# Relative-position attention with table rows that carry their own constants, read back in groups of 32 rows

## The chip, the core and the metric

The kernel runs on one core of one Trainium2 chip. The core has TensorE (matrix products), VectorE, ScalarE and GpSimd (element-wise work), SyncE (which issues transfers here) and 16 DMA engines that move data between DRAM and the on-chip memory of 128 partitions. In the profile they are PE (PEld is TensorE's weight load), DVE, ACT, POOL, SP and DMA. The metric is the device time of one execution, in microseconds; less is better.

## What is computed

One transformer layer on 16 sequences of 512 tokens of 256 values: a modulated layer norm, attention with 16 heads of 16 values, and a mixture of 32 experts. The change concerns the attention, whose scores have two terms that depend on the distance of the two tokens:

```python
rel = jnp.arange(t)[None, :] - jnp.arange(t)[:, None]
rel_pos = jnp.clip(rel + ATT_SPAN, 0, 2 * ATT_SPAN - 1)          # ATT_SPAN = 128
p2c_pos = jnp.clip(-rel + ATT_SPAN, 0, 2 * ATT_SPAN - 1)
scores = jnp.einsum('bhqd,bhkd->bhqk', Q, K) * scale
c2p = jnp.einsum('bhqd,shd->bhqs', Q, pos_key) * scale           # s: 256 positions
c2p = jnp.take_along_axis(c2p, rel_pos[None, None, :, :], axis=-1)
p2c = jnp.einsum('bhkd,shd->bhks', K, pos_query) * scale
p2c = jnp.take_along_axis(p2c, p2c_pos[None, None, :, :], axis=-1)
scores = scores + c2p + jnp.swapaxes(p2c, -1, -2)
ctx = jnp.einsum('bhqk,bhkd->bhqd', jax.nn.softmax(scores, axis=-1), V)
```

Everything is in fp32. The kernel keeps that precision in places by splitting a number into a rounded part and a rest, both in fp32r, a format that TensorE multiplies faster than fp32.

## The kernel before

The stages run one after the other: setup (which also fills the scratch in DRAM with zeros), qkv (16 sequences; norm, projections, and the stores of `stack` and `vals` to DRAM), attention (256 heads, one per sequence and head number), post (16 sequences; output projection, second norm, routing) and experts. Only attention, the value part of qkv, the context loads of post and the zero filling are touched.

In attention a head has four tiles of 128 queries by 512 keys. Each engine runs its own loop over turns of four heads (HPT), and semaphores connect them. The work of a head, with the lines of the profile:

- SyncE loads `st` (queries and keys with their bias rows, L589) into the lower or upper 64 partitions by the head's parity, and the head pair's table of positions `tab` (L592).
- TensorE makes the tables of both distance terms, `generate` (L823), in two halves: 512 tokens by 256 positions each. VectorE (L758) and ScalarE (L702) copy them to genC and genP, one of four buffers each.
- ScalarE's `write` (L713) stores them to the scratch arrays scrC and scrP in DRAM, with rows 384 apart. SyncE's `shear` (L612) reads them back with a row step of 383, so that each row is shifted by one against the row before it: that turns positions into distances. The wait for the write stands at L605. The read brings a window of 384 per row into CS and PS.
- Where the distance is clipped, the row's end value holds. VectorE's `fill` (L771) writes it to the blocks that lie wholly beyond, and GpSimd's `fix` (L675, L685) adds it in the triangles of the diagonal blocks, after the read has landed.
- TensorE: score (L834; st uses 64 of the 128 rows of the array), transposes of PS added on the same bank (L839, 2 to 4 of them), turn (L848, four transposes of the probabilities), weigh (L876, fp32, value product into b_X). VectorE's `bias` (L783) adds CS and takes the row extreme, ScalarE takes the exponential (L720) and copies the turned probabilities (L728). VectorE copies b_X to cx for a head pair (L811), SyncE stores it to `ctxd` (L617), 17 rows for each head.

The tables are made three heads ahead (AHEAD), scores run six tiles ahead of the value product (LEAD). In SyncE's loop a head's turn is: wait until the head's scores are done, load st and tab of four heads on, read back the tables of three heads on, and for every second head the context stores and the value load.

Of the kernel before, what the change touches and what calls it, by code (L numbers as in the profile page):

```python
# [22 lines left out]
F32 = mybir.dt.float32  # L23
# [13 lines left out]
PITCH = S + SPAN  # L37
WIN = PITCH
# [46 lines left out]
def build_setup(nc, d):  # L85

    with ExitStack() as ctx:
# [45 lines left out]
        def _(sp):  # L133
# [14 lines left out]
            for t in ("scrC", "scrP"):  # L148
                for i in range(d[t].shape[0]):
                    size = d[t].shape[1] - 2 * P  # L150
                    sp.dma_start(d[t][i, 0:size].rearrange("(p n) -> p n", p=P),
                                 zero[:, 0:size // P]).then_inc(zdone, 16)
                    sp.dma_start(d[t][i, size:size + 2 * P].rearrange("(p n) -> p n", p=P),
                                 zero[:, 0:2]).then_inc(zdone, 16)
                    n += 32
# [146 lines left out]
def build_qkv(nc, d):  # L302
# [3 lines left out]
    with ExitStack() as ctx:  # L306
# [20 lines left out]
        v = sb("qk_v", [P, PAIRS, TT, 2, DKS])  # L327
# [10 lines left out]
        hi_ready, lo_ready, v_ready = sem("qk_hi"), sem("qk_lo"), sem("qk_v_ready")  # L338
        stored = sem("qk_stored")
# [5 lines left out]
        def _(sp):  # L345
            credit(sp, [stats, powered, normed, transposed, modulated, split, projected, vprod,
                        hi_ready, lo_ready, v_ready], [stored])
# [14 lines left out]
            with sp.Fori(0, B // 2) as bb:  # L362
                for u in range(2):
# [11 lines left out]
                    sp.dma_start(d["vals"][bass.ds(b, 1)].squeeze(0), v[:, :, :, :, :]  # L375
                                 .rearrange("p h t j e -> p h (t j e)")).then_inc(stored, 16)
# [5 lines left out]
        def _(pool):  # L382
            nc.gpsimd.memset(v[:, :, :, :, :], 1.0).then_inc(v_set, 1)
# [27 lines left out]
        def _(dve):  # L411
# [26 lines left out]
            with dve.Fori(0, B // 2) as bb:  # L438
                for u in range(2):
# [18 lines left out]
                    for t in range(TT):  # L458
                        dve.wait_ge(vprod, at(b * TT + 2 * (t // 2) + 2))
                        nc.vector.tensor_tensor(v[:, :, t, :, 0:DK], p_v[t // 2][:, (t % 2) * D:(t % 2) * D + D]  # L460
                                                .rearrange("p (h j e) -> p h j e", h=PAIRS, j=2),
                                                bv[:, :].rearrange("p (h j e) -> p h j e", h=PAIRS, j=2), ALU.add).then_inc(v_ready, 1)

        @block.tensor
        def _(pe):
# [12 lines left out]
            with pe.Fori(0, B) as b:  # L478
# [11 lines left out]
                pe.wait_ge(v_ready, at(b * TT))  # L490
# [10 lines left out]
def build_attention(nc, d):  # L501
# [4 lines left out]

    with ExitStack() as ctx:
        sb, ps, sem = alloc(nc, ctx)  # L510
        HPT = 4
        TURNS = B * H // HPT
        TILES = HPT * TT
        AHEAD = 3
        LEAD, TLEAD = TT + 2, TT
        ident = sb("at_ident", [P, P])
        tri = sb("at_tri", [P, 2, P])
        ones = sb("at_ones", [P, 2 * P])
        tri_val = sb("at_tri_val", [P, 2, TT - 1, P])

        st = [sb(f"at_st{u}", [P, 2, T], F32R) for u in range(2)]
        tab = [sb(f"at_tab{u}", [P, 2, S], F32R) for u in range(2)]
        val = [sb(f"at_val{u}", [P, TT, 2 * DKS]) for u in range(2)]
        genC = [sb(f"at_genC{i}", [P, TT, S]) for i in range(HPT)]
# [1047 lines left out]
```

## Time and profile before

| | |
|---|---|
| device time, median of 3 runs | 6503.77 us (6496.32 to 6506.06) |
| device time of the profiled execution | 6494.53 us |
| its span (first to last instruction) | 6492.7 us |
| TensorE busy | 5712.6 us, 88% |
| VectorE, ScalarE, GpSimd busy | 50%, 40%, 25% |
| granted TensorE clock, mean | .924 |

By the timeline, setup ends at about 125 us, qkv at 545, attention runs from 550 to 3717, post to 4100, and the experts to the end. The views that are used below: the busy time by stretch gives for each stretch its start and end, its length, the busy time of PE, PEld, DVE, ACT and POOL with the number of instructions, then the TensorE clock that was granted (as a share of full speed), the mean busy share of the 16 DMA engines and what they moved in GB/s. The groups of instructions give line, engine, operation, tiles and shapes, the count, then busy time and mean ns of one, then the idle time just before them and what ended it. The timeline lists runs of instructions in order of time. The waits say which instruction waited for which, with the total, the count and the longest.

### The profile page before, as it was taken

To read this page: it belongs to the slowest core of one execution; us is meant where nothing else is said; L and a number is where in the kernel's file an instruction comes from. 1 tells how busy PE (TensorE), PEld (TensorE's weight loads), DVE (VectorE), ACT (ScalarE), POOL (GpSimd) and SP (SyncE) were. 2 spreads that over 40 slices of the span, in tenths; PEclk is the share of its full clock that TensorE was granted. 3 is DMA by queue.
4 is the path that set the end of the run, shared out by engine and by line. 5 is a ranking of instruction groups with operands and counts; after the bars stand their busy time and mean duration, and the time that the engine had idled before them with its cause. 6 is when DMAs were issued, how large, how long until landed. Compare 5 with 4: busy or idle time off the path is not lost. (4 is left out here: it accounts for less than half of the span.)

```text
span 6492.7 us, 101891 instructions
## 1 busy us (share of the span) xinstructions
PE 5712.6 (88%) x27980; PEld 3856.6 (59%) x27980; DVE 3244.1 (50%) x6637; ACT 2618.5 (40%) x4210; POOL 1648.6 (25%) x1436
## 2 busy tenths in 40 slices
PE   5445899999998999899999866899999999999999
PEld 3433444444444444444444455688888888888888
DVE  3343455444445455445454467455555555555555
ACT  1112444444444444444444411344444434443434
POOL 0002233232232223222322211222222222222222
PEclk7767999999999999999999967899999999999999
DMA  4546787787878778787888733333333333333333
GB/s 107 176 165 211 246 252 245 247 252 247 248 246 247 245 246 249 244 247 246 250 249 249 240 110 115 131 106 120 109 120 120 108 119 107 124 102 123 103 123 108
DMA packets 787840, 1185.49 MB, mean 183 GB/s; under 512 B 46352, under 2 KB 629297, under 8 KB 787692
## 3 DMA queue, kind: packets, MB, share of 16 engines
q1 hardware_dynamic: 513084, 912.41, 44.9%
q10 hardware_dynamic: 274736, 272.86, 12.8%
q8 instruction: 7, 0.11, 0.0%
q14 instruction: 13, 0.11, 0.0%
HBM read 808.88 MB, written 376.25 MB: 183 GB/s over the span
## 5 line engine op out<-in xcount | busy, mean ns | idle before, releaser
L720 ACT ACTIVATE at_probs<-at_scores,at_negmax 128x512 f32<-128x512 f32 x1030 | 743.0, 721 | 1517.6 <-DVE at_negmax L783 1505.2
L783 DVE CUSTOM_DVE_ANT_0 at_scores<-at_bS,at_CS 128x512 f32<-128x512 f32 x1030 | 707.7, 688 | 1152.0 <-PE at_bS L839 1145.6
L876 PE MATMUL at_bX<-at_probsT,at_val 128*32 128x512 f32 (+1 forms) x2048 | 1115.2, 627 | 119.3 <-ACT at_probsT L728 119.2
L1339 POOL TENSOR_TENSOR ex_wlo<-ex_raw,ex_whi 128x768 fp32r<-128x768 f32 x266 | 494.1, 1859 | 1686.4 <-ACT ex_whi L1366 1686.4
L1382 ACT ACTIVATE ex_hidhi<-ex_hid 128x512 fp32r<-128x512 f32 x528 | 333.9, 632 | 1074.0 <-DVE ex_hid L1403 1035.5
L1397 DVE SCALAR_TENSOR_TENSOR ex_gated<-ex_pu,ex_raw,ex_silu 128x512 f32<-128x512 f32 x528 | 396.7, 751 | 702.9 <-ACT ex_silu L1378 542.6
L834 PEld LDWEIGHTS at_bS<-at_st 64*128 64x128 f32 x1030 | 194.8, 189 | 923.3 <-issue 639.1
L685 POOL TENSOR_TENSOR at_CS<-at_CS,at_tri_val 128x384 f32<-128x384 f32 x259 | 259.0, 1000 | 1772.7 <-DMA at_CS<-scrC 1772.7
L848 PE MATMUL at_bT<-at_ident,at_probs 128*128 128x128 f32 x4112 | 640.7, 280 | 0.0
L1443 PE MATMUL ex_po<-ex_whi,ex_hidhi 128*128 128x256 f32 x2112 | 612.4, 290 | 25.8 <-DVE ex_hidlo L1406 23.7
L839 PE MATMUL at_bS<-at_ident,at_PS 128*128 128x128 f32 x3346 | 609.9, 296 | 0.0
L1443 PE MATMUL ex_po<-ex_whi,ex_hidlo 128*128 128x256 f32 x2112 | 600.5, 284 | 0.0
L1443 PE MATMUL ex_po<-ex_wlo,ex_hidhi 128*128 128x256 f32 x2112 | 600.3, 284 | 0.0
L728 ACT ACTIVATE at_probsT<-at_bT 128x512 f32<-128x512 f32 x1028 | 599.4, 583 | 0.0
L1406 DVE TENSOR_TENSOR ex_hidlo<-ex_hid,ex_hidhi 128x512 fp32r<-128x512 f32 x528 | 381.0, 722 | 410.1 <-ACT ex_hidhi L1382 410.1
L834 PE MATMUL at_bS<-at_st 64*128 64x512 f32 x1030 | 528.8, 513 | 6.6 <-POOL at_PS L685 6.6
L839 PEld LDWEIGHTS at_bS<-at_ident,at_PS 128*128 128x128 f32 x3346 | 355.7, 144 | 261.9 <-issue 261.9
L848 PEld LDWEIGHTS at_bT<-at_ident,at_probs 128*128 128x128 f32 x4112 | 505.2, 146 | 0.4 <-issue 0.4
L1443 PEld LDWEIGHTS ex_po<-ex_whi,ex_hidhi 128*128 128x128 f32 x2112 | 404.4, 191 | 102.3 <-issue 65.6
L1403 DVE TENSOR_TENSOR ex_hid<-ex_gated,ex_share 128x512 f32<-128x512 f32 x528 | 449.1, 851 | 18.2
L758 DVE COPY at_genC<-at_bC 128x512 f32<-128x512 f32 x520 | 359.3, 691 | 195.8 <-PE at_bC L823 161.2
L823 PE MATMUL at_bC<-at_tab,at_st 64*128 64x256 f32 x1040 | 275.8, 347 | 174.9 <-DMA at_tab<-tabs 169.3
(169 smaller groups left out, 8950.7 us busy)
## 6 DMA issues: line engine op xcount, KB each, us to landing
at_CS<-scrC SPq DMA_DIRECT2D x259, 768.0 KB, 4.5
at_PS<-scrP SPq DMA_DIRECT2D x259, 768.0 KB, 6.5
ex_share<-wT SPq DMA_DIRECT2D x267, 512.0 KB, 4.3
scrC<-at_genC ACTq DMA_DIRECT2D x260, 512.0 KB, 4.2
scrP<-at_genP ACTq DMA_DIRECT2D x260, 512.0 KB, 5.4
ex_raw<-in_wexp SPq DMA_DIRECT2D x267, 385.0 KB, 3.1
at_st<-stack SPq DMA_DIRECT2D x260, 192.0 KB, 5.8
at_tab<-tabs SPq DMA_DIRECT2D x260, 128.0 KB, 6.5
```

The source lines that it names most:

```text
L720: nc.scalar.activation(probs[t % 2][:, :], scores[t % 2][:, :], ACT.Exp, bias=negmax[:, qb:qb + 1], scale=-1.0).then_inc(exped, 1)
L728: nc.scalar.activation(probsT[n % 2][:, :, qb * P:(qb + 1) * P], b_T[tr % 2][:, :] .rearrange("p (k q) -> p k q", q=P), ACT.Copy).then_inc ...
L783: nc.vector.tensor_tensor_reduce(out=scores[t % 2][:, :], in0=b_S[t % 2][:, :], in1=CS[n % HPT][:, col(qb, 0):col(qb, T)], scale=-SCALE, s ...
L834: nc.tensor.matmul(b_S[t % 2][:, :], st[u][rows, 0, qb * P:(qb + 1) * P], st[u][rows, 1, :], start=True, stop=True)
L839: mm = nc.tensor.matmul(b_S[t % 2][:, kb * P:(kb + 1) * P], PS[n % HPT][:, c:c + P], ident[:, :], start=False, stop=True, is_transpose=Tru ...
L848: mm = nc.tensor.transpose(b_T[tr % 2][:, kb * P:(kb + 1) * P], probs[tr % 2][:, kb * P:(kb + 1) * P], ident[:, :])
L876: nc.tensor.matmul(b_X[n // 2][r:r + rows, :], val[n // 2][:, kb, DKS * (n % 2):DKS * (n % 2) + rows], probsT[n % 2][:, kb, :], start=kb = ...
L1339: nc.gpsimd.tensor_tensor(w_lo[j][:, :], raw[j][:, 0:WCOLS], w_hi[j][:, :].bitcast(F32), ALU.subtract).then_inc(w_split, 1)
L1397: nc.vector.scalar_tensor_tensor(out=gated[h][:, :], in0=p_u[h][:, :], scalar=raw[j][:, WCOLS + 1:WCOLS + 2], in1=silu[h][:, :], op0=ALU.a ...
L1403: nc.vector.tensor_tensor(hid[h][:, :], gated[h][:, :], share[j][:, h * T:(h + 1) * T], ALU.mult).then_inc(steps, 1)
L1406: nc.vector.tensor_tensor(hid_lo[h][:, :], hid[h][:, :], hid_hi[h][:, :].bitcast(F32), ALU.subtract).then_inc(split, 1)
L1443: mm = nc.tensor.matmul(o, x[h][:, s], w[j][:, w0], start=False, stop=True, skip_group_check=True)
```

## The change

Each row of a table now ends in 32 copies of its end value. GpSimd's `edge` writes them into genC (in front) and genP (behind), so a row has 288 values in a pitch of 320. `write` is on SyncE, and `shear` reads groups of 32 rows, each group into its 32 partitions, 32 columns further on than the group before: within a group the shift is less than 32, so the constants at the row's end cover all that the shift uncovers. What lies beyond is constant in whole runs; GpSimd's `fill` writes it (three runs in CS and one in PS), and where a block of PS is wholly constant, TensorE transposes a column that is broadcast. `fix`, VectorE's `fill`, the triangles and `ones` are gone. The scratch has four slots, without a margin.

`tab` is loaded once for all head pairs. st has zeros in the unused half, so that all products use the whole array, for the score, the tables and the value product. The value product is made in two parts: ScalarE's copy rounds the turned probabilities to fp32r (p_hi), VectorE's new `lower` makes the rest (p_lo), and `val` holds the two parts of the values side by side, 34 columns for each head. qkv makes these parts (twelve VectorE operations per sequence in place of four), so `vals` and `ctxd` are twice as large; post loads both parts of the context and adds them on GpSimd (`join`).

The tables are made four heads ahead, scores run seven tiles ahead, and the value product stands in front of the turn. genC and genP have two buffers instead of four: a copy into one waits until the table of two heads before is written to DRAM and its constants are copied (`written`, `filled`). SyncE's first load waits for all memsets (27,936 values per partition; before, for those of st).

```diff
...
-PITCH = S + SPAN
-WIN = PITCH
+EDGE = 32
+GROUPS = P // EDGE
+ROW = S + EDGE
+PITCH = EDGE + S + EDGE
+PSW = 3 * P
+VROWS = 2 * DKS
+CXR = 64 + VROWS
-        HPT = 4
-        AHEAD = 3
-        LEAD, TLEAD = TT + 2, TT
+        HPT = 8
+        RING = 4
+        AHEAD = 4
+        LEAD = 7
+        LAG = 2
...
-                        nc.vector.tensor_tensor(v[:, :, t, :, 0:DK], p_v[t // 2][:, (t % 2) * D:(t % 2) * D + D]
...
+                        nc.vector.tensor_tensor(vf[:, t, :], p_v[t // 2][:, (t % 2) * D:(t % 2) * D + D], bv[:, :],
+                                                ALU.add).then_inc(v_summed, 1)
...
+                        nc.vector.tensor_copy(v[:, :, t, :, 0, 0:DK], vf[:, t, :]
...
+                        nc.vector.tensor_tensor(v[:, :, t, :, 1, 0:DK], vf[:, t, :]
...
-            def shear(m, n):
...
-                    src = bass.AP(a.tensor, a.offset, [[PITCH - 1, P], [P * PITCH, TT], [1, WIN]])
...
+            sp.dma_start(tab[:, :, 0, :].bitcast(F32), d["tabs"][:, :, 0, :].rearrange("g p s -> p g s"))\
+                .then_inc(consts, 16)
...
+            def write(it, n):
+                m, i = it * HPT + n, n % RING
+                sp.wait_ge(edged, at(m + 1))
+                sp.sem_inc(issued, 1)
+                sp.wait_ge(c_sheared[i], dma_at(GROUPS * lap(it, n)))
+                sp.wait_ge(p_sheared[i], dma_at(GROUPS * lap(it, n)))
+                for t, src, c0 in (("scrC", genC, 0), ("scrP", genP, EDGE)):
+                    sp.dma_start(d[t][i].rearrange("(t p n) -> p t n", p=P, n=PITCH)[:, :, c0:c0 + ROW],
+                                 src[n % 2][:, :, :]).then_inc(written[i], 16)
+
+            def shear(it, n):
+                m, i = it * HPT + n, n % RING
+                sp.wait_ge(written[i], dma_at(2 * lap(it, n) + 2))
+                sp.sem_inc(issued, 1)
+                sp.wait_ge(filled, at(m + 1))
+                for g in range(GROUPS):
+                    r = slice(EDGE * g, EDGE * g + EDGE)
+
+                    for t, first, dst, done in (("scrC", EDGE, CS[i][r, SPAN - P + EDGE * g:], c_sheared[i]),
+                                                ("scrP", EDGE - 1, PS[i][r, 0, EDGE * g:], p_sheared[i])):
+                        a = d[t][i, EDGE * g * PITCH + first:]
+                        src = bass.AP(a.tensor, a.offset, [[PITCH - 1, EDGE], [P * PITCH, TT], [1, ROW]])
+                        step = T + P if t == "scrC" else PSW
+                        sp.dma_start(bass.AP(dst.tensor, dst.offset, [list(dst.ap[0]), [step, TT], [1, ROW]]),
+                                     src).then_inc(done, 16)
...
-                    sp.wait_ge(scored, at(TT * (m + 1)))
-                    load_head(m + HPT, n)
-                    shear(m + AHEAD, n + AHEAD)
...
+                    write(it, n + AHEAD)
+                    if n % 2 == 1:
+                        pair = it * (HPT // 2) + n // 2
+                        sp.wait_ge(scored, at(TT * (m + 1)))
+                        sp.sem_inc(issued, 1)
+                        load_pair(pair + RING, n // 2)
+                        sp.wait_ge(paired, at(pair))
+                        sp.sem_inc(issued, 1)
+                        store((pair + HEADS // 2 - 1) % (HEADS // 2), (n // 2 + 1) % 2)
+                        load_vals(pair + 1, (n // 2 + 1) % 2)
+                    shear(it, n + AHEAD - 1)
...
+            for u in range(RING):
+                nc.gpsimd.memset(st[u][:, :, :].bitcast(F32), 0.0)
+            nc.gpsimd.memset(tab[:, :, 1:3, :].bitcast(F32), 0.0)
...
+            for i in range(RING):
+                last = nc.gpsimd.memset(CS[i][:, :], 0.0)
+            last.then_inc(cleared, 1)
+
+            def edge(it, n):
...
+                nc.gpsimd.tensor_copy(genC[i][:, :, 0:EDGE],
+                                      genC[i][:, :, EDGE:EDGE + 1].to_broadcast([P, TT, EDGE]))
...
+            def fill(it, n):
+
+                m, i = it * HPT + n, n % RING
+                pool.wait_ge(biased, at(TT * (m - RING + 1)))
+                pool.sem_inc(edging, 1)
+                for r in range(1, TT):
+                    w = (r - 1) * P + P - EDGE
+                    nc.gpsimd.tensor_copy(CS[i][:, col(r, 0):col(r, w)],
+                                          genC[n % 2][:, r, EDGE:EDGE + 1].to_broadcast([P, w]))
...
+            def lower(it, k):
...
+                nc.vector.tensor_tensor(p_lo[n % 2][:, :, s], b_T[k % 2][:, :].rearrange("p (k q) -> p k q", q=P),
+                                        p_hi[n % 2][:, :, s].bitcast(F32), ALU.subtract).then_inc(lowered, 1)
...
-                nc.tensor.matmul(b_S[t % 2][:, :], st[u][rows, 0, qb * P:(qb + 1) * P], st[u][rows, 1, :],
+                    pe.wait_ge(p_sheared[i], dma_at(GROUPS * (lap(it, n) + 1)))
+                pe.wait_ge(biased, at(t - 1))
+                nc.tensor.matmul(b_S[k % 2][:, :], st[u][:, j, qb * P:(qb + 1) * P], st[u][:, 2, :],
...
+                for part in (p_hi, p_lo):
+                    mm = nc.tensor.matmul(b_X[u][0:CXR, :], val[u][:, kb, 64 * j:64 * j + CXR], part[n % 2][:, kb, :],
+                                          start=j == 0 and kb == 0 and part is p_hi,
+                                          stop=j == 1 and kb == TT - 1 and part is p_lo)
...
+            def join(b, u, n):
+
+                pool.wait_ge(ctx_in[u], n * (16 * CTX))
+                nc.gpsimd.tensor_tensor(ct[u][:, :, :], ct[u][:, :, :], cl[u][:, :, :], ALU.add).then_inc(joined, 1)
```

On SyncE, two heads of the loop before. `at_CS<-scrC` is the read of a table, `ctxd<-at_cx` the context store; here and below rows of waits and registers are left out:

```order
L589 DMA at_st<-stack 48x2x512
L592 DMA at_tab<-tabs 64x512
L612 DMA at_CS<-scrC 128x4x384
L612 DMA at_PS<-scrP 128x4x384
L617 DMA ctxd<-at_cx 17x512
L617 DMA ctxd<-at_cx 17x512
L598 DMA at_val<-vals 128x136
L589 DMA at_st<-stack 48x2x512
L592 DMA at_tab<-tabs 64x512
L612 DMA at_CS<-scrC 128x4x384
L612 DMA at_PS<-scrP 128x4x384
```

And now an odd head in the loop after, up to the first two of its reads:

```order
L616 DMA scrC<-at_genC 128x4x288
L616 DMA scrP<-at_genP 128x4x288
L598 DMA at_st<-stack 48x2x512
L598 DMA at_st<-stack 48x2x512
L637 DMA ctxd<-at_cx 34x512
L637 DMA ctxd<-at_cx 34x512
L604 DMA at_val<-vals 128x4x34
L604 DMA at_val<-vals 128x4x34
L632 DMA at_CS<-scrC 32x4x288
L632 DMA at_PS<-scrP 32x4x288
```

The writes have come over from ScalarE's queue, in front of the loads and the reads; `at_tab` has gone, and the two reads of a head have become eight. An even head has only the two writes and the eight reads.

On TensorE, one tile with a half of the tables, before (at_bS is the score bank, at_bT that of the turned probabilities, at_bX that of the value product):

```order
L834 MATMUL at_bS1<-at_st0 128x512
L839 MATMUL at_bS1<-at_ident,at_PS1 128x128 x4
L848 MATMUL at_bT1<-at_ident,at_probs1 128x128 x4
L823 MATMUL at_bC<-at_tab0,at_st0 128x256 x2
L823 MATMUL at_bP<-at_tab0,at_st0 128x256 x2
L876 MATMUL at_bX0<-at_probsT0,at_val0 32x512
```

And such a tile now:

```order
L844 MATMUL at_bS0<-at_st1 128x512
L851 MATMUL at_bS0<-at_ident,at_PS2 128x128 x4
L873 MATMUL at_bX0<-at_phi0,at_val0 98x512
L873 MATMUL at_bX0<-at_plo0,at_val0 98x512
L860 MATMUL at_bT0<-at_ident,at_probs0 128x128 x4
L828 MATMUL at_bC<-at_tab,at_st3 128x256 x2
L834 MATMUL at_bP<-at_tab,at_st3 128x256 x2
L844 MATMUL at_bS1<-at_st1 128x512
L851 MATMUL at_bS1<-at_ident,at_PS2 128x128 x4
```

The value product has two parts and stands in front of the turn, the table products at the end; the next tile's score follows.

## Rows read from the trace of the kernel before

**Rows 1.** Stretch, us; busy us by engine; granted clock; DMA share; GB/s. Attention stage.

```profile
700.00:3600.00 2900.00, 2670.30 (x11660) 1335.53 (x11659) 1431.69 (x3451) 1380.57 (x2380) 871.70 (x952) 0.95 0.80 248
```

**Rows 2.** DMA issues, 700 to 3600 us: count, KB each, us to landing.

```profile
at_CS<-scrC SPq DMA_DIRECT2D x238, 768.0 KB, 4.5
```

**Rows 3.** Timeline of TensorE: start, us, line, operation, tiles, count, [idle before].

```profile
2018.60 0.50 PE L834 MATMUL at_bS<-at_st 64*128 64x512 f32 x1
2019.03 0.66 PE L839 MATMUL at_bS<-at_ident,at_PS 128*128 128x128 f32 x4
2019.53 0.60 PE L848 MATMUL at_bT<-at_ident,at_probs 128*128 128x128 f32 x4
2020.06 1.03 PE L876 MATMUL at_bX<-at_probsT,at_val 128*17 128x512 f32 x2
2021.02 0.50 PE L834 MATMUL at_bS<-at_st 64*128 64x512 f32 x1
...
2022.95 0.49 PE L823 MATMUL at_bC<-at_tab,at_st 64*128 64x256 f32 x2 [0.40 <-DMA at_tab<-tabs]
2023.28 0.40 PE L823 MATMUL at_bP<-at_tab,at_st 64*128 64x256 f32 x2
2023.61 1.03 PE L876 MATMUL at_bX<-at_probsT,at_val 128*17 128x512 f32 x2
```

**Rows 4.** Waits of SyncE's queue, 700 to 3600 us: total, times, longest.

```profile
SPq L612 <- DMA scrP<-at_genP: 1509.7, 179, 9.4
SPq L605 <- DMA scrP<-at_genP: 478.9, 59, 9.4
```

**Rows 5.** Busy time by stretch, five stretches with one kind of transfer each.

```profile
600.50:602.50 2.00, 2.00 (x8) 0.79 (x9) 1.14 (x3) 1.44 (x3) 0.00 (x0) 1.00 1.07 401
577.00:580.00 3.00, 1.51 (x4) 0.75 (x4) 0.00 (x0) 0.00 (x0) 2.39 (x3) 0.50 1.09 385
2022.20:2024.00 1.80, 1.40 (x9) 0.75 (x7) 1.13 (x3) 0.88 (x2) 0.00 (x0) 1.00 0.07 24
410.00:418.00 8.00, 8.00 (x47) 6.93 (x47) 1.38 (x4) 0.00 (x0) 1.01 (x1) 0.94 0.52 195
556.50:562.50 6.00, 1.53 (x5) 1.26 (x6) 0.69 (x1) 0.60 (x1) 4.88 (x5) 0.50 1.01 200
```

**Rows 6.** Timeline of TensorE in the expert stage.

```profile
4800.40 0.63 PE L1430 MATMUL ex_pu<-ex_hhi,ex_whi 128*128 x2
4800.86 0.63 PE L1430 MATMUL ex_pu<-ex_hlo,ex_whi 128*128 x2
```

**Rows 7.** Costliest groups of the page: a fp32r subtraction.

```profile
L1406 DVE TENSOR_TENSOR ex_hidlo<-ex_hid,ex_hidhi 128x512 fp32r<-128x512 f32 x528 | 381.0, 722 | 410.1 <-ACT ex_hidhi L1382 410.1
```

**Rows 8.** Groups by line and shape, VectorE, attention stage.

```profile
L783 DVE CUSTOM_DVE_ANT_0 at_scores<-at_bS,at_CS 128x512 f32<-128x512 f32 x952 | 654.3, 688 | 1058.8 <-PE at_bS L839 1054.2 <-ACT at_probs L720 3.5
L758 DVE COPY at_genC<-at_bC 128x512 f32<-128x512 f32 x476 | 328.9, 691 | 150.3 <-PE at_bC L823 146.7
```

**Rows 9.** Timeline of GpSimd at the start of the attention stage.

```profile
552.30 7.90 POOL L660 MEMSET at_CS<- 128x2304 f32 x4
```

**Rows 10.** Timeline of SyncE's queue: how long one issue takes.

```profile
598.63 0.51 SPq L612 DMA_DIRECT2D at_PS<-scrP  x1
```

**Rows 11.** Waits in the qkv stage, 300 to 500 us.

```profile
ACT qk_qhi L406 <- DMA vals<-qk_v: 169.1, 8, 21.5
```

**Rows 12.** Post stage: timeline of GpSimd, then a group of VectorE.

```profile
3869.11 1.02 POOL L1035 TENSOR_TENSOR po_rstd<-po_var,po_power 128x4 f32<-128x4 f32 x1 [15.90 <-DVE po_var L1126]
...
3870.98 2.34 POOL L1025 TENSOR_TENSOR po_base<-po_xt,po_bias 128x1024 f32<-128x1024 f32 x1 [0.16 <-POOL po_bias L1022]
...
L1131 DVE TENSOR_SCALAR po_hn<-po_x,po_mv,po_rstd 128x256 f32<-128x256 f32 x64 | 59.9, 996 | 0.0
```

**Rows 13.** Busy time by stretch: the turn into attention, and post.

```profile
500.00:600.00 100.00, 40.40 (x146) 28.44 (x147) 29.70 (x72) 19.43 (x32) 24.52 (x24) 0.56 0.60 190
3800.00:3900.00 100.00, 67.95 (x416) 61.34 (x416) 75.28 (x215) 17.85 (x30) 20.30 (x15) 0.69 0.35 113
```

More of the change, by code:

```diff
@@ new lines, in _, with load_pair @@
+            for j in range(2):
+                sp.dma_start(tab[64 * j:64 * j + 64, :, 1 + j, :].bitcast(F32),
+                             d["tabs"][:, 64 * j:64 * j + 64, 1, :].rearrange("g p s -> p g s"))\
+                    .then_inc(consts, 16)
+            def load_pair(pair, u):
+                for j in range(2):
+                    sp.dma_start(st[u][64 * j:64 * j + 48, j::2 - j, :].bitcast(F32),
+                                 d["stack"][bass.ds((2 * pair + j) % HEADS, 1)].squeeze(0)
+                                 .rearrange("z r t -> r z t")).then_inc(head_in[u], 16)
@@ L731, in _ @@
             for n in range(AHEAD):
                 for half in range(2):
[L733 to L750 removed]
+                    p_copy(0, n, half)
@@ L827, in score, with generate @@
-            def score(it, t):
-                n, qb = t // TT, t % TT
-                u, rows = rows_of(n)
+            def generate(it, n, half):
+                m = it * HPT + n
+                u, j = n // 2 % RING, n % 2
+                if half == 0 and j == 0:
+                    pe.wait_ge(head_in[u], dma_at(2 * (it + n // HPT) + 2))
+                pair = (it * (HPT // 2) + n // 2) % PAIRS
+                pe.wait_ge(c_out, at(2 * m + half))
+                for a in range(2):
+                    blk = 2 * half + a
+                    mm = nc.tensor.matmul(b_C[:, a * S:(a + 1) * S], st[u][:, j, blk * P:(blk + 1) * P],
+                                          tab[:, bass.ds(pair, 1), 0, :].squeeze(1), start=True, stop=True)
+                mm.then_inc(c_made, 1)
+                pe.wait_ge(p_out, at(2 * m + half))
+                for a in range(2):
+                    blk = 2 * half + a
+                    mm = nc.tensor.matmul(b_P[:, a * S:(a + 1) * S], st[u][:, 2, blk * P:(blk + 1) * P],
+                                          tab[:, bass.ds(pair, 1), 1 + j, :].squeeze(1), start=True, stop=True)
+                mm.then_inc(p_made, 1)
@@ L853, in _, with step @@
+            def step(it, k):
+                t, tr, made = stages(k)
+                score(it, t)
+                if k >= 0:
+                    weigh(it, k)
+                if tr >= 0:
+                    turn(it, tr)
+                if made:
+                    generate(it, *made)
+            pe.wait_ge(consts, 16 * (1 + 2 * RING + 3))
             for n in range(AHEAD):
                 for half in range(2):
-                    generate(n, n, half)
-            for t in range(LEAD):
-                score(0, t)
-                if t in before:
-                    generate(*before[t])
-                if t >= 2:
-                    turn(0, t - 2)
@@ L862, in _ @@
[L862 to L879 removed]
+                    generate(0, n, half)
@@ L882, in build_post @@
+            for k in range(-LEAD, 0):
+                step(0, k)
+            with pe.Fori(0, TURNS) as it:
+                for k in range(HPT * TT):
+                    step(it, k)
 def build_post(nc, d):
```

427 lines of the change are left out of this document (184 added, 243 removed).

## Prediction

> **What bounds the kernel now.** The change works almost wholly in the attention stage, so I first read the busy time by stretch [rows 1]: from 700 to 3600 us TensorE is busy 92% of the time at a granted clock of .95 (1 is 2.4 GHz, .5 the lower level of 1.2), VectorE 49%, and the DMA engines .80. Then the DMA issues of the same stretch [rows 2]: 238 reads of at_CS mean 238 heads, so a head takes 2900/238 = 12.18 us, and all 256 take 3119 of the 6494.5 us. Two limits lie close together there. The first is TensorE itself: in its order of time [rows 3] a tile without table products runs from one score product to the next in 2.42 us (2018.60 to 2021.02): score .43, transposes .49, turn .53, value product .96. The half tables add some .7 in two tiles of four (2022.95 to 2023.61), so four tiles need about 11 us. The second is the way through DRAM: SyncE waits 1509.7 + 478.9 us for a table write to land before it may read it back [rows 4], 8.4 us of each 12.18. The DMA engines are thus full in bursts and idle between them. What each kind of transfer gets when it has the engines to itself I read from short stretches [rows 5]: 401 GB/s for the read into 128 partitions, 385 for the table writes out of 128 partitions, 200 for the loads of at_st and at_tab, which go to 48 and 64 partitions and alternate between the lower and the upper half. A ctxd store of 17 rows leaves the share at .07, one engine of 16, which moves 24 GB/s.
>
> **The change, part by part.**
>
> *TensorE.* Every product uses the whole array. What such a product costs is in the expert stage [rows 6]: two of 512 columns start .46 us apart from the next two, .233 each. A head then needs 4 scores (.93), 13 transposes (1.59, at .49 for four), 16 turns (2.12), 8 value products of 512 columns (1.86) and 8 table products of 256 columns (.93): 7.4 us instead of about 11. The value product goes in front of the turn, which covers part of the wait for the exponential.
>
> *VectorE.* The four constants of a head go away (GpSimd copies them now); `lower` is new, four 128x512 subtractions with fp32r output, .722 us each by a like one among the experts [rows 7]. With four biases at .688, two copies at .691 [rows 8] and half a context copy, it needs at least 7.4 us a head: 2.75 + 2.89 + 1.38 + .34. ScalarE keeps its work. GpSimd's six copies of a head hold 1,216 elements a partition; at .86 ns per element (2304 in 1.98 us [rows 9]) that is a little over 1 us: hidden.
>
> *SyncE.* All transfers are now issued here, 13 a head on the mean; at .51 us [rows 10] that is 6.6 us. In front of the eight reads of head m+3 now stands the write of head m+4. Queued behind its wait are the loads, the ctxd stores and those reads. With four heads of lead the writes of the next heads are in the queue when a head's reads land, so the wait for a write that costs 8.4 us now mostly runs while the engines work on something. I cost it at nothing; the cover is one head's write (3 us) plus the reads in front (6 us).
>
> *DMA engines.* So their own time becomes the bound. Per head:
> - Writes: 2 x 128x4x288 x 4 B = 1.180 MB at 385 GB/s: 3.06 us.
> - Reads: the same 1.180 MB, 25% less than now, but in eight transfers of 32 partitions instead of two of 128. Bounds: 401 GB/s (2.94 us) and 200 (5.90). I take 5.90, since the loads to 48 and 64 partitions are the nearer rows, and those also alternate between halves without getting more.
> - at_st: .197 MB at 200 to 385: .51 to .98; I take .75. at_tab is loaded once instead of per head.
> - at_val: 512 pieces of 136 B a head, 32 per engine. By bytes at 385 .18; and if each took as long as a 1 KB piece of a write (.043 us at 24 GB/s) 1.4. I take .45.
> - ctxd: two stores of 34 rows a pair, so 34 rows of 2 KB a head. Spread over 16 engines .18 us, all on one 2.9. The stack stores with an outer count of 8 show a share of .52 [rows 5], so the engine count follows a divisor of the outer count: 17 rows on 1, 34 on 2. That makes 1.45 us on two engines, as long as now on one, and I put it on the path, as these two also carry their part of everything else.
>
> The sum is 3.06 + 5.90 + .75 + .45 + 1.45 = 11.6 us a head, against 7.4 for TensorE and VectorE and 6.6 for SyncE. The gain is .57 x 256 = 146 us.
>
> The Trainium skill ("SBUF — State Buffer", "Door 1: The DMA port swizzle") speaks against this change: partitions 0 to 31 reach only 8 of 16 ports, 189 GB/s measured, and two transfers to the two halves hardly overlap. By that figure the reads would take an estimated 6.2 us and the head 11.9; the row of 200 agrees with it, and no run here shows 32 partitions alone. On the ctxd term the skill ("DMA: Bandwidth & Descriptors", "Why a DMA increments its semaphore by 16 and not by 1") says that the number of engines is the largest one up to 16 that divides the outer counts of both sides; the shares of .07 and .52 agree. Without the rule, 34 rows over all 16 engines, the sum would be 10.3.
>
> *Around the loop.* qkv: the vals store grows by .557 MB a batch, and the next batch waits for that store (ScalarE, 169.1 us in eight batches [rows 11]), so it counts in full: 1.4 us at 385 GB/s, 2.8 at 200; I take 1.9, x16 = 30. Its eight new VectorE operations stand behind the other work, but TensorE only waits for the first four. post: `join` is a 128x1024 sum on GpSimd like po_base, 2.34 us, x16 = 38. It doesn't lie on GpSimd's own path (15.90 us of idle in front [rows 12]), but VectorE's po_hn runs at 996 ns for 128x256 beside such work, where 128x512 takes 688 elsewhere, so it costs between 0 and 38; I take 38. Start of attention: the first load now waits for all memsets, 27,936 elements a partition x .86 = 24 us instead of 1.8, and the whole of tabs comes in front of the first product (2 MB, 5 to 10 us, less what was loaded before): +27. Together +95.
>
> **Sum:** 6494.5 (profiled execution) - 146 + 95 = 6443. The median of the runs lies 9 us above the profiled one, so about 6450.
>
> **The rivals.**
>
> *(b) The ctxd tail is hidden.* While two engines store, the others run ahead, and if the reads are held up at the partitions and not in the engines, the two catch up there. 10.15 us a head: -520 + 95, about 6080. For it: the stores come in front of the reads. Against: those two engines also share the work at the same partitions.
>
> *(c) The reads keep the full rate*, because eight transfers are in flight over all partitions: 8.7 us a head, -891 + 95, about 5710. For it: a ring of several transfers. Against: the alternating loads at 200.
>
> *(d) Slower: TensorE's clock.* TensorE would work 7.4 of 11.6 us and wait the rest in one piece, for the reads of the next head. The clock was .56 from 500 to 600 us, where it works 40% [rows 13], and .69 from 3800 to 3900. At .56 the head costs 7.4/.56 = 13.2 us, above the DMA sum: +261 + 95, about 6860. It decides from a clock below 7.4/11.6 = .64, so .69 wouldn't do it. For it: long waits once a head. Against: 64% of work is nearer to the second stretch than to the first.
>
> That the edit doesn't do what it says isn't a case of its own: the order of instructions shows all parts.
>
> **How the numbers follow.** The forecast (a) has .50, (b) .17, (c) .10, (d) .21, and .02 stay for what I haven't thought of. With the ends of at_st and at_val, (a) runs from 11.1 to 12.8 us a head, 6320 to 6760. About a third of it lies at or above the present time, since 6450 is only 54 below. The range takes (a) and (b) and half of (d): 5900 to 6860. Measurements of this kernel tell about .2% from no change, 6491 to 6517. Faster: .33 of (a), (b), (c) and .01 = .61; same .05; slower: .12 of (a), (d) and .01 = .34.
>
> **What would show it.** In the profile after, the DMA share of the stage should be near 1 with 230 to 240 GB/s; at_CS reads in flight should move about 200 GB/s, and 385 or more would be (c). TensorE should wait for p_sheared some 4 us a head, VectorE and ScalarE with it. A granted clock near .6 in the stage and TensorE busy all through would be (d). SyncE waiting for `written` as long as now would mean that the lead doesn't hide the round trip, and that the sum over transfers isn't the bound. The period of a qkv batch should grow by about 1.9 us, that of post by at most 2.4, and the first score should come some 27 us later. I'd be wrong above all if a 32-partition transfer isn't held to half rate, which moves 740 us.

## The result: 3.2% faster, more than forecast

The changed kernel takes 6289.23 us (median of 4 runs, 6287.21 to 6295.6) against 6500.05 (4 runs, 6495.92 to 6506.06) of the kernel before: a ratio of 0.968, 95% interval 0.9667 to 0.9693, or 211 us less. The forecast was 6450, about 50 less. The direction came out as told, and so did the bound; the size is four times the forecast.

The sum can be made again by stage, from the timelines of both profiled executions (spans 6492.7 and 6293.4):

| | before | after | difference | forecast |
|---|---|---|---|---|
| qkv, one of 16 batches (from one vals store to the next) | 24.88 | 26.25 | 16 x 1.37 = +22 | +30 |
| attention, first memset to first table product | 8.5 | 41.1 | +33 | +27 |
| attention, first table product to post's first instruction | 3162 | 2863 | -299 | -146 |
| post, one of 16 batches | 20.40 | 22.78 | 16 x 2.38 = +38 | +38 |
| sum | | | -206 | -51 |

The spans differ by 199 us. The 7 that the table has too many are setup, 2 us longer, and post as a whole, from its first instruction to the experts' first product: 389 and 432 us, 43 more and not 38. The three additions came to 93 us by the table (98 with post as a whole) for the 95 of the forecast. All of the miss lies in the attention loop: a head takes 11.04 us (616 tiles between 1000 and 2700 us, four to a head) where the forecast had 11.6 and the kernel before 12.19 (558 tiles).

The busy time by stretch of the changed kernel (columns as in [rows 1], which the first line answers to):

```profile
700.00:3400.00 2700.00, 2033.75 (x12016) 1682.14 (x12015) 1659.69 (x3554) 1436.92 (x2453) 452.80 (x1470) 0.82 0.99 244
1999.50:2002.50 3.00, 3.00 (x14) 2.61 (x13) 1.39 (x3) 1.48 (x3) 0.00 (x0) 0.50 1.09 212
2003.50:2006.00 2.50, 2.50 (x20) 2.21 (x19) 2.08 (x5) 1.42 (x3) 0.00 (x0) 0.98 1.09 357
2008.75:2010.25 1.50, 1.50 (x14) 1.35 (x13) 1.44 (x4) 1.34 (x3) 1.50 (x6) 1.00 0.17 55
2010.75:2011.25 0.50, 0.50 (x6) 0.42 (x4) 0.50 (x3) 0.38 (x2) 0.00 (x0) 1.00 0.86 298
2013.00:2016.00 3.00, 1.83 (x13) 1.22 (x11) 2.46 (x7) 1.39 (x3) 0.35 (x2) 1.00 1.09 193
```

First line: the DMA share has gone from .80 to .99, TensorE's busy share from 92% to 75%, and its clock from .95 to .82. The transfers are the bound now. The other lines walk through one pair of heads: reads of 32 partitions at 193 to 212 GB/s (the second and the last line), table writes at 357, then a stretch in which only the two engines that store ctxd work (share .17, 55 GB/s), and behind it one in which reads have started beside them at 298.

Its DMA issues, and the waits of SyncE's queue and of TensorE (700 to 3400 us; [rows 2] and [rows 4] are the rows of before):

```profile
at_CS<-scrC SPq DMA_DIRECT2D x977, 144.0 KB, 6.6
```

```profile
SPq L632 <- POOL at_PS L706: 110.4, 55, 2.4
```

```profile
PE at_bS L844 <- DMA at_PS<-scrP: 471.8, 122, 4.3
```

977 reads of a quarter table are 244 heads. The 1988.6 us that SyncE waited for a table write to land (700 to 3600 us) are gone altogether; what it still waits for on a semaphore is 110 us for the constants. The packet records, which give each packet's start and length, agree: between 1000 and 2700 us no packet is on its way for 12.0% of the time before and 0.0% after. TensorE waits for its reads 122 times, every second head, 3.9 us each. That SyncE doesn't wait doesn't mean that it is free: in its timeline some issues take far longer than others, which I put down to full queues of the DMA engines. In the kernel before, at a DMA share of .80, no issue of a read took more than .52 us:

```profile
2002.51 1.34 SPq L637 DMA_DIRECT2D ctxd<-at_cx  x2
2004.31 3.14 SPq L604 DMA_DIRECT2D at_val<-vals  x2
2007.57 2.30 SPq L632 DMA_DIRECT2D at_CS<-scrC  x1
2009.92 0.43 SPq L632 DMA_DIRECT2D at_PS<-scrP  x1
```

One issue takes .43 us at the end, and 2.30 just ahead of it.

### The profile page after: what moved, and what is told of

It is laid out like the page before. It is cut to its first block and busy times, and to the rows that moved or that the text cites. A ratio compares the mean times of both kernels' runs of the same rounds, so it can differ in the third digit from the quotient of the medians.

```text
span 6293.4 us, 103407 instructions
## 1 busy us (share of the span) xinstructions
PE 4993.8 (79%) x28005; PEld 4205.2 (67%) x28005; DVE 3490.8 (55%) x6758; ACT 2635.1 (42%) x4214; POOL 1236.2 (20%) x1987
## 5 line engine op out<-in xcount | busy, mean ns | idle before, releaser
L741 ACT ACTIVATE at_phi<-at_bT 128x512 fp32r<-128x512 f32 x1029 | 615.5, 598 | 1312.7 <-PE at_bT L860 1292.2
L791 DVE TENSOR_TENSOR at_plo<-at_bT,at_phi 128x512 fp32r<-128x512 f32 x1028 | 709.4, 690 | 500.6 <-ACT at_phi L741 480.1
L844 PE MATMUL at_bS<-at_st 128*128 128x512 f32 x1031 | 512.1, 497 | 500.2 <-DMA at_PS<-scrP 500.2
L860 PEld LDWEIGHTS at_bT<-at_ident,at_probs 128*128 128x128 f32 x4116 | 580.3, 156 | 198.5 <-issue 36.3
L873 PE MATMUL at_bX<-at_phi,at_val 128*98 128x512 f32 x1024 | 541.0, 528 | 203.1 <-DMA at_val<-vals 203.1
L860 PE MATMUL at_bT<-at_ident,at_probs 128*128 128x128 f32 x4116 | 695.0, 297 | 0.0
L844 PEld LDWEIGHTS at_bS<-at_st 128*128 128x128 f32 x1031 | 223.1, 216 | 539.0 <-issue 531.2
L692 POOL COPY at_genC<-at_genC 128x128 f32<-128x128 f32 x260 | 76.2, 293 | 2372.0 <-DVE at_genC L770 2344.1
L851 PEld LDWEIGHTS at_bS<-at_ident,at_PS 128*128 128x128 f32 x3350 | 460.8, 149 | 102.8 <-issue 39.7
L873 PE MATMUL at_bX<-at_plo,at_val 128*98 128x512 f32 x1024 | 447.1, 437 | 0.0
```

The costliest lines, as they stand in the source:

```text
L741: nc.scalar.activation(p_hi[n % 2][:, :, qb * P:(qb + 1) * P], b_T[k % 2][:, :] .rearrange("p (k q) -> p k q", q=P), ACT.Copy).then_inc(ro ...
L791: nc.vector.tensor_tensor(p_lo[n % 2][:, :, s], b_T[k % 2][:, :].rearrange("p (k q) -> p k q", q=P), p_hi[n % 2][:, :, s].bitcast(F32), AL ...
L844: nc.tensor.matmul(b_S[k % 2][:, :], st[u][:, j, qb * P:(qb + 1) * P], st[u][:, 2, :], start=True, stop=True)
L851: mm = nc.tensor.matmul(b_S[k % 2][:, kb * P:(kb + 1) * P], table, ident[:, :], start=False, stop=True, is_transpose=True, skip_group_chec ...
L860: mm = nc.tensor.transpose(b_T[k % 2][:, kb * P:(kb + 1) * P], probs[k % 2][:, kb * P:(kb + 1) * P], ident[:, :])
L873: mm = nc.tensor.matmul(b_X[u][0:CXR, :], val[u][:, kb, 64 * j:64 * j + CXR], part[n % 2][:, kb, :], start=j == 0 and kb == 0 and part is ...
```

## The experiments

Theory A: a head is bound by the sum of its transfers; what cost more or less than forecast is to be found among them. Theory B: TensorE, which waits once in two heads and then starts at half clock, sets the end together with the chain through VectorE. A third one came up on the way: SyncE's issuing (C). The experiments ran on three chips. On that of the context store, of every fourth partition, of both together and of the missing sum the kernel before took 6546 us (6519 to 6559); on the other two it took 6489 and 6496. So I compare the time of a head (1700 us over the tiles between 1000 and 2700 us, four to a head), and ratios to the kernel before on the same chip. Where a ratio is given, the time is the median of 4 runs; the other kernels ran once.

### The context store on 16 engines

```diff
-        cx = [sb(f"at_cx{u}", [CXR, T]) for u in range(2)]
+        cx = [sb(f"at_cx{u}", [64 + CROWS, T]) for u in range(2)]        # CROWS = 48
-                    sp.dma_start(d["ctxd"][bass.ds(2 * pair + j, 1)].squeeze(0), cx[u][64 * j:64 * j + VROWS, :])\
+                    sp.dma_start(d["ctxd"][bass.ds(2 * pair + j, 1)].squeeze(0), cx[u][64 * j:64 * j + CROWS, :])\
```

> The changed kernel, but each ctxd store has 48 rows instead of 34 (the 14 more are zeros that nobody reads), so that it spreads over 16 DMA engines instead of 2. Theory A (the head is bound by the sum of its transfers, 11.04 us, and the two engines that store ctxd are alone for about 1.9 us of every 22.1): the two alone disappear, the additional bytes cost .1 to .25 us a head, so about 10.3 us a head and 6289 - 190 = 6100 us. The term as it was predicted (1.45 us a head on the path) would give 9.8 us and about 5980. Theory B (TensorE, which waits once a head and runs at .82 of its clock, and the chain through VectorE set the end): no change, 6280 to 6300.

Measured: 6154.99 us, ratio 0.9403 (0.9352 to 0.9455); a head 10.29 us, .75 less.

```profile
1000.00:2700.00 1700.00, 1354.30 (x8096) 1130.63 (x8097) 1116.30 (x2396) 969.24 (x1654) 304.93 (x990) 0.86 1.07 266
```

The DMA share is above 1 now (packets overlap a little), at 266 GB/s. So the head is bound by the transfers, as A has it, since TensorE's work wasn't touched; and the tail of the two engines is worth some .75 to .95 us a head (the 28 KB more in each head take between nothing and .2), not the 1.45 that I had on the path.

### Groups on every fourth partition

```diff
-                    r = slice(EDGE * g, EDGE * g + EDGE)
+                    r = slice(g, P, GROUPS)
```

> The changed kernel, but the 32 rows of a group land on every fourth partition (g, g+4, g+8, ...) instead of 32 neighbouring ones: same number of transfers, same bytes, same sources; the tables then stand on the wrong rows, so only the time and the trace count. Theory A (a transfer to 32 neighbouring partitions runs at half rate because of which partitions these are): a 1152-byte piece of the reads takes 51 to 57 ns instead of 102, the reads of a head 3.3 us instead of 5.6, the head about 8.7 us, the whole about 5690 us. If the half rate comes from the size of a transfer or from there being eight of them: no change, 6289. Theory B (TensorE and the chain): between 6200 and 6289.

Measured: 6046.93 us; a head 9.94 us. In the packet records the pieces of 1152 bytes are half writes and half reads. In the changed kernel 39% of them are slow (over 75 ns; 103 on the mean) and the others take 54; here 10% are slow and the others take 51.5. So the rate hangs on which partitions a transfer goes to, as A says: the same number of transfers of the same size, spread over all partitions, runs at the full rate. But the head is 1.2 us longer than the 8.7 that its transfers were expected to add up to, and the DMA share fell:

```profile
1000.00:2700.00 1700.00, 1403.27 (x8380) 1160.17 (x8381) 1161.63 (x2481) 1004.00 (x1711) 316.04 (x1026) 0.87 0.91 272
```

Something else is the bound here.

### Both together

Both edits above, nothing else.

> Both edits together: ctxd stores of 48 rows, and the groups on every fourth partition (tables on the wrong rows, so only time and trace count). Theory A: transfers of 3.25 + 3.3 + 1.35 + .25 = 8.1 us a head, near the 7.7 us that VectorE needs; the head 8.1 to 8.5, the whole 5540 to 5640 us, and VectorE busy over 90% of the stage. Theory B: no more than 100 us below 6289.

Measured: 6114.85 us; a head 10.13 us, no less than with the second edit alone (9.94). Neither A (8.1 to 8.5) nor B (no gain against 11.04) is right. SyncE's timeline tells why:

```profile
2002.17 0.59 SPq L633 DMA_DIRECT2D at_CS<-scrC  x1
2002.81 0.60 SPq L633 DMA_DIRECT2D at_PS<-scrP  x1
2003.45 0.60 SPq L633 DMA_DIRECT2D at_CS<-scrC  x1
...
2016.94 2.15 SPq L599 DMA_DIRECT2D at_st<-stack  x2
2019.47 1.40 SPq L638 DMA_DIRECT2D ctxd<-at_cx  x2
2021.36 1.03 SPq L605 DMA_DIRECT2D at_val<-vals  x2
```

It issues almost without a pause: a read to every fourth partition takes .60 us to issue (.64 from one to the next), where one to neighbouring partitions takes .43. Sixteen of these are 10.3 us of the 20.3 of a pair of heads, and the stores, loads and writes fill the rest. Theory C: SyncE's issuing is the bound of this kernel. The trace alone doesn't show that: two issues of at_st take 2.15 us here, where one took .36 in the kernel before, so for a part of the time it is SyncE that is held up. The next experiment tests it.

### Two groups of 64 on every second partition

```diff
-EDGE = 32
+EDGE = 64
-                    r = slice(EDGE * g, EDGE * g + EDGE)
+                    r = slice(g, P, GROUPS)
```

> The first experiment's kernel, with rows that end in 64 constants, and two groups of 64 rows per table, each on every second partition (tables on the wrong rows, so only time and trace count). Bytes 1.311 MB each way; four reads a head instead of eight. Theory C (the third experiment was limited by SyncE's issuing: eight reads at .60 us and the five other issues fill the head's 10.2 us): SyncE needs 2.6 us less a head, so the transfers are the bound again, 3.65 + 3.4 + 1.6 = 8.7 us a head, 1.5 less than in the third experiment. If the third experiment was limited by TensorE, its clock, or VectorE: no change from 10.2.

Measured: 5615.83 us; a head 8.40 us, 1.7 less than with eight reads, although each head moves 11% more table bytes.

```profile
1000.00:2700.00 1700.00, 1486.18 (x9925) 1253.66 (x9923) 1357.99 (x2936) 1193.73 (x2024) 382.92 (x1212) 0.96 1.06 355
```

That fits C and not the other case, no change, and with the issues out of the way A again: a DMA share of 1.06 at 355 GB/s. The step over the partitions and the bytes of a piece changed along with the number of issues; what each of them gave by itself isn't shown. TensorE's clock is .96 here; in the changed kernel and these variants of it, it is by and large the higher the shorter a head is: .77 at 14.41 us (below), .83 at 11.04, .87 at 9.94. VectorE is at 80% and TensorE at 87%, so their floor is near.

### Rows with 128 constants, one read per table

```diff
-EDGE = 32
+EDGE = 128
```

With it go the fills that have nothing left to do. The first experiment's stores are kept.

> The first experiment's kernel (ctxd stores of 48 rows), and rows that end in 128 constants instead of 32: one read of 128 partitions per table in natural order instead of four of 32; a third more bytes to write and to read (1.573 MB each per head). Theory A (rate by the partitions of a transfer): writes 1.573 MB at 359 GB/s 4.38 us, reads at 385 GB/s 4.09, others 1.6: 10.1 us a head against 10.28 of the first experiment, and every 1536-byte piece of the reads at about 66 ns, no more 130. If the rate of the reads stayed at 200: reads 7.9 us, 13.8 us a head. Theory C (SyncE's issuing, which was the limit of the third experiment with .60 us for each read) has no part here: seven issues a head, about 3.5 us.

Measured: 6018.16 us; a head 9.96 us, .3 less than the first experiment with a third more bytes in writes and reads, at 353 GB/s; 96% of its pieces of 1536 bytes take 65 ns. It takes the half rate away by the simplest means, with the rows in their natural order, and gives most of the gain back in bytes.

### No sum in post

```diff
-                nc.gpsimd.tensor_tensor(ct[u][:, :, :], ct[u][:, :, :], cl[u][:, :, :], ALU.add).then_inc(joined, 1)
+                pool.sem_inc(joined, 1)
```

> The changed kernel without the sum of the two context parts in post: GpSimd only counts the semaphore on, so the low part is left out of the output; the loads stay. If the 2.35 us of the sum are what made a post batch 2.45 us longer: 16 x 2.45 = 39 us less, about 6250. If the two more loads did it: no change.

Measured: 6300.61 us on the slower chip, which says nothing by itself; the stage does. A post batch takes 20.40 us again, as before the change. The groups of VectorE's po_hn, of the changed kernel (first) and of this one:

```profile
L1161 DVE TENSOR_SCALAR po_hn<-po_x,po_mv,po_rstd 128x256 f32<-128x256 f32 x64 | 88.2, 1437 | 0.0
```

```profile
L1161 DVE TENSOR_SCALAR po_hn<-po_x,po_mv,po_rstd 128x256 f32<-128x256 f32 x64 | 56.3, 938 | 0.0
```

The loads stayed, so the 2.38 us a batch come from the sum alone. VectorE's norm is half as long again while GpSimd adds: four of these a batch, .5 us each, are 2.0 of the 2.38.

### An empty queue once a head

```diff
                 sp.wait_ge(edged, at(m + 1))
                 sp.sem_inc(issued, 1)
+                if n >= AHEAD:
+                    sp.wait_ge(c_sheared[(n - 2) % RING], dma_at(GROUPS * (lap(it, n - 2) + 1)))
+                    sp.wait_ge(p_sheared[(n - 2) % RING], dma_at(GROUPS * (lap(it, n - 2) + 1)))
```

> The changed kernel, with one more wait in front of each head's table write on SyncE: until the reads issued just before have landed. So the queue of the DMA engines is empty once a head, while all transfers stay the same. If the changed kernel is fast because its queue never runs empty (as the prediction has it, the wait for a landed write then costs nothing), each head now pays issue and landing once, the 2 to 2.5 us between the last piece of a transfer and the next transfer's first, and perhaps SyncE's issue time of the following reads: 13 to 14 us a head, 6800 to 7050 us, slower than the kernel before. If the lead over the round trip is not what matters, 11.1 us a head and no change from 6289.

Measured: 7167.05 us; a head 14.41 us, 3.4 more, with all transfers the same. SyncE's new wait stands in every head, 5.8 us on the mean (1000 to 2800 us, 125 heads), and the stretches follow behind it.

```profile
SPq L617 <- DMA at_PS<-scrP: 719.4, 125, 7.1
```

```profile
1000.00:2700.00 1700.00, 1077.29 (x5783) 863.09 (x5781) 808.14 (x1710) 683.68 (x1180) 219.23 (x708) 0.77 0.80 187
2012.50:2014.80 2.30, 0.81 (x6) 0.48 (x4) 2.12 (x5) 1.71 (x4) 0.67 (x3) 1.00 0.56 98
```

The share is back at the .80 of [rows 1]. So the change gains only as long as the queue doesn't run empty; with one landing awaited per head it is 10% slower than the kernel before. The price is higher than I expected (2 to 2.9). By the packet records nothing is on its way for 12.9% of the time, 1.9 us a head. Of the rest, some goes where the last reads run out, as in the last line, the end of one head at 98 GB/s, and some into the packets themselves: those of a head take 11.5 us of 16 engines instead of 10.9, and 51% of the pieces of 1152 bytes are slow instead of 39%.

That the queue is necessary doesn't say that it is enough. The change also cut TensorE's work, about 11 us a head before by the prediction's sum, and no run gives the kernel before the longer lead alone, or the shorter products alone.

### A version that beats both

The C table has 128 constants and one read; the P table keeps 32, on every fourth partition. For that qkv writes the keys into `stack` in the order (row, group), the score reads them back in natural order, and the transposes of PS use an identity whose rows are in the same order, so that everything behind them is as it was. Context stores of 48 rows.

```diff
+                sp.dma_start(bass.AP(dst.tensor, dst.offset, [list(dst.ap[0]), [T + P, TT], [1, CROW]]),
+                             bass.AP(a.tensor, a.offset, [[CPITCH - 1, P], [P * CPITCH, TT], [1, CROW]]))\
+                    .then_inc(c_sheared[i], 16)
+                for g in range(GROUPS):
+                    a, dst = d["scrP"][i, g * PITCH + EDGE - 1:], PS[i][g:P:GROUPS, 0, EDGE * g:]
...
-                nc.tensor.matmul(b_S[k % 2][:, :], st[u][:, j, qb * P:(qb + 1) * P], st[u][:, 2, :],
+                nc.tensor.matmul(b_S[k % 2][:, :], st[u][:, j, qb * P:(qb + 1) * P],
+                                 st[u][:, 2, :].rearrange("p (b r g) -> p b g r", g=GROUPS, r=EDGE),
```

> A version that computes the reference: ctxd stores of 48 rows; the C table with 128 constants and one read of 128 partitions; the P table in groups of 32 rows, each on every fourth partition, for which qkv stores the keys in that order and the score reads them back in natural order, and the transposes use a permuted identity. Writes and reads 1.376 MB each: 3.83 + 3.7 + 1.6 = 9.1 us a head by theory A, SyncE 10 issues a head, about 6 us. So 1.2 us a head below the first experiment, the ratio to the kernel before near .90, if neither TensorE's strided reads nor the finer qkv operations cost something; with .2 us a tile of these .93.

Measured: 5806.89 us, ratio 0.8955 (0.893 to 0.898); a head 8.95 us. What the finer order costs shows in two places: the score's product takes 664 ns instead of 450 in the kernel with two groups, and a qkv batch 28.1 us instead of 26.25. The score's products, in the kernel with two groups (first) and in this one (1000 to 2700 us):

```profile
L845 PE MATMUL at_bS<-at_st 128*128 128x512 f32 x810 | 364.4, 450 | 212.8 <-DMA at_PS<-scrP 212.3
```

```profile
L860 PE MATMUL at_bS<-at_st 128*128 128x512 f32 x760 | 504.6, 664 | 153.0 <-DMA at_PS<-scrP 152.2 <-DVE at_negmax L796 0.2
```

The .2 us a tile are those of the expectation, but the ratio is that of the case without them: the head isn't the longer for it.

Then the start of the stage: the loads wait only for the memsets of what they load into.

```diff
-                nc.gpsimd.memset(val[u][:, :, :].bitcast(F32), 0.0)
+                last = nc.gpsimd.memset(val[u][:, :, :].bitcast(F32), 0.0)
+            last.then_inc(cleared, 1)
...
+            sp.wait_ge(emptied, 1)
             for n in range(AHEAD):
                 write(0, n)
```

> The mixed version, with the loads of attention waiting only for the memsets of what they load into; the tables' memsets go on beside the loads. The first table product stands 41.1 us after the first memset in the changed kernel; 13.2 us of memsets (7.9 for CS, 5.3 for PS) leave that way, so it should stand about 28 us after, and the whole should be 13 us shorter than the mixed version: ratio to the kernel before .893 against .8955, a difference that the interval hardly shows and the trace does.

Measured: 5785.11 us, ratio 0.8909 (0.8893 to 0.8926). TensorE's first table product, in the mixed version and in this one, whose first memsets start at 601.56 and 596.95:

```profile
645.98 0.77 PE L844 MATMUL at_bC<-at_tab,at_st 128*128 128x256 f32 x2 [77.02 <-DMA at_st<-stack]
```

```profile
627.95 0.77 PE L847 MATMUL at_bC<-at_tab,at_st 128*128 128x256 f32 x2 [63.70 <-DMA at_st<-stack]
```

From the first memset on, 44.4 us have become 31.0, the 13 us of the expectation (its 28 us started from the 41.1 of the changed kernel). That the whole is shorter by as much isn't shown: the two intervals nearly touch, the two were measured on different chips, and in the two profiled executions the loop behind takes 14 us longer in the second (2330 and 2344 us), so that first memset to post is 2375 us in both.

## Why the forecast fell short

**The bound.** Right: [rows 4] were the price of the round trip, and it went to nothing once the queue was kept full; the 3.4 us a head that the drained queue costs show it from the other side. The DMA share of .99 and 244 GB/s were forecast as near 1 and 230 to 240.

**The sum of the transfers.** This is the step that failed: right in its mechanism, 5% too large, and 5% of a head is .56 us, times 256 heads 143 us, nearly three times the net gain that I forecast. The time lies in the stated range, but between the two stories that the range was made of: (a) ended at 6320, and (b) was 6080. By terms, in us a head (the measured ones from the stretches above and the packet records between 1000 and 2700 us):

| term | forecast | measured | from |
|---|---|---|---|
| writes | 3.06 | 3.30 | 1.180 MB at 357 GB/s |
| reads | 5.90 | 5.55 | packets of 1152 B less the writes: 5.94 us of each engine, 1.07 at once |
| at_st | .75 | .54 | 96 pieces of 2 KB at 90 ns, over 16 engines |
| at_val | .45 | .50 | packets of 136 B |
| ctxd alone | 1.45 | .70 | 6.3% of the time with two packets on their way |
| engines partly busy around that gap, and what else is missing | 0 | .45 | not measured: what is left of 11.04 |
| sum | 11.6 | 11.04 | |

Two terms carry the miss, and the others partly cancel (writes and the rest up, at_st down). I had put the whole time of the two storing engines on the path, with the hidden tail as a rival of its own (b) at 6080. It is neither: for a pair of heads they store some 2.8 us each, and are alone for 1.4 of them, since the other engines go on into the next reads (the 298 GB/s stretch). They don't go on at once: SyncE's issue of the first of these reads lasts from 2007.57 to 2009.87, and the two are alone around its end. I gave all or nothing a chance each, and nothing to the half that came. The first experiment sets the price at .75 to .95. The other term is the reads: only 39% of the pieces are slow where all the reads would be 50%, so about a fifth of the reads doesn't pay the half rate. That isn't the tail's doing alone, for it is 40% in the first experiment too. Where some of them are, the traces do show: in the stretch at 298 GB/s only reads and the ctxd stores are under way, and with the queue emptied once a head 51% are slow, about as many as there are reads. Why they escape no run settles.

**Half rate for the reads.** Right for most of them, by the second experiment, for the reason that was given: the rate is that of the partitions. The Trainium skill ("SBUF — State Buffer", "Door 1: The DMA port swizzle") lists 0 to 31 as reaching half of the ports; here 32 neighbours took 193 to 212 GB/s, and with the same transfers spread over all partitions the slow pieces fell from 39% to 10%. That the engines are less busy there (.91) isn't the reason: with groups of 64 on every second partition, at 1.06, 2% of the pieces are slow, and with the queue emptied once a head, at .80, 51% are. The Trainium skill ("SBUF — State Buffer", "Can I just issue two DMAs to hit both halves?") calls one transfer over all 128 partitions the only way to all 16 ports. These runs got the full rate without it: pieces to 32 rows on every fourth partition took 51.5 ns, and with 64 rows on every second one the stage ran at 355 GB/s, against 353 with 128 partitions in one transfer. (c) fell for the changed kernel.

**The two engines.** 34 rows went to two, as the Trainium skill ("DMA: Bandwidth & Descriptors", "Why a DMA increments its semaphore by 16 and not by 1") has it, with 55 GB/s for twice the 24 of [rows 5]; with 48 rows the stretches of two engines alone are gone (0.0% of the time with two packets on their way, against 6.3%).

**TensorE's clock, (d).** The clock did fall, to .82 in the stage, and to .50, the lower level of 1.2 GHz, in the stretch behind a wait (1999.5 to 2002.5). But .82 is above the .64 from which it would decide, and the head got shorter with the transfers alone; with shorter heads the clock rose to .96. TensorE waits for its reads in every second head only, 1.9 us a head on the mean where I had some 4. Theory B is out.

**SyncE.** Forecast at 6.6 us a head and not a bound; right for the changed kernel, at .43 us for a read that isn't held up. With .60 and the reads twice as fast it became the bound, or close to it. An engine that is free is so for one speed of its neighbours.

**The additions.** qkv 22 for 30, start 33 for 27, post 38 for 38 (43 as a whole). That their sum fits so well is partly luck, since the misses have both signs. That `join` costs its full length was the upper end of the range, for the reason given, and the run without the sum shows it.

## What to carry to other kernels

When a change moves the bound from a wait to a sum, make the sum to a few per cent before trusting its difference from the present time: here 5% of a head was three times the net. Look at which engines carry the odd transfers (a row count of 17 or 34 put everything on one or two here), and at which partitions a transfer goes to: padding a store to 48 rows took 7% from a head for an edit of a few lines. Spreading the reads over every fourth partition took 10%, and with fewer, larger reads on every second one 24%, but in these two the tables stand on the wrong rows; the version that puts them right needs edits in qkv, score and transposes, and took 19% (8.95 us). And keep the transfer queue from running empty: here one awaited landing per head cost 3.4 us.

## What I had not expected of the hardware

- A transfer to every fourth partition takes longer to issue: .60 us on SyncE against .43 for 32 neighbours, with the same bytes.
- Issues on SyncE got long where the transfers were the bound (DMA share .99): single ones of 2.30 us, and two of at_val in 3.14, without a wait on a semaphore showing. That full queues hold them up is my reading and not shown.
- A moving operand read in steps costs TensorE: the score's 512 columns in fp32r took 664 ns with the keys read in steps of four values against 450 in the kernel with two groups, at nearly the same clock (.97 and .96).
